# Where TensorE turns the rows and makes the lists of the expert units, in a layer with a linear recurrence and expert-choice routing

## The diff under test

`EARLY` goes. All units have their lists made inside layer 1 and copied by VectorE inside its loop over the tiles, from units 10 on again in psT, and ScalarE normalises the rows of unit u+1 behind the second weighing of unit u-1. TensorE turns the rows of unit u ahead of layer 2 of unit u-1, as units 1 to 8 did, and waits there for the copy of the list of unit u+1. Four groups of four units differ from this: in units 9 to 12 the list is made ahead of the first tile of layer 1, in 13 to 16 ahead of the fifth, in units 17 to 20 ahead of the first tile while the rows are turned ahead of the seventh tile of the layer 1 before, and in units 21 to 24 ahead of the first tile while the rows are turned behind the first tile of layer 2. The other units make the list ahead of the third tile.

```diff
@@ list_psum @@
             at = 2 * P + 8 * u
-            if u >= EARLY + LISTED:
-                return psum[2][:, 1, 0:VALS * CT]
             return psR[:, at:at + VALS * CT] if u <= LISTED else psT[:, 0, 0:VALS * CT]
@@ ScalarE @@
                     if u >= 1:
                         weigh(u - 1, 0)
-                    if EARLY <= u < NU - 1:
-                        normalise(u + 1)
                     for k in sums[2:]:
                         round_sum(k)
                     if u >= 1:
                         weigh(u - 1, 1)
-                    if 1 <= u < EARLY:
-                        normalise(u + 1)
+                        if u + 1 < NU:
+                            normalise(u + 1)
@@ VectorE @@
-                    if v and u >= EARLY:
-                        keep_list(dve, v)
                     for m in range(KH):
                         lo(u, m)
...
-                        if v and u < EARLY and m == (5 if late else 3):
+                        if v and m == (5 if late else 3):
                             keep_list(dve, v)
@@ TensorE, turn @@
-                        if u <= EARLY:
-                            pe.wait_ge(f_lc, u + LISTED)
+                        pe.wait_ge(f_lc, min(u + LISTED, NU))
@@ TensorE @@
+                LIST_AT = {"as before": 2, "list first": 0, "list late": 4, "turns in layer 1": 0, "turns in layer 2": 0}
+
+                def order_of(u):
+
+                    for first, last, order in ((9, 13, "list first"), (13, 17, "list late"), (17, 21, "turns in layer 1"),
+                                               (21, 25, "turns in layer 2")):
+                        if first <= u < last:
+                            return order
+                    return "as before"
+
@@ layer1 @@
-                        if v and u < EARLY and m == (5 if u == 0 or late else 2):
+                        if v and m == (5 if u == 0 or late else LIST_AT[order_of(u)]):
                             make_list(pe, v)
-                        if v and u >= EARLY and m == 3:
-                            pe.wait_ge(f_lc, v + 1)
+                        if m == 6 and order_of(u + 1) == "turns in layer 1":
+                            turn(u + 1)
@@ between_tiles @@
+                        if t == 0 and order_of(u) == "turns in layer 2":
+                            turn(u)
@@ the loop over the units @@
                 for u in range(NU):
-                    if 1 <= u <= EARLY:
-                        turn(u)
                     if u >= 1:
+                        if order_of(u) not in ("turns in layer 1", "turns in layer 2"):
+                            turn(u)
                         layer2(u - 1, between_tiles(u))
-                    if EARLY <= u < NU - 1:
-                        turn(u + 1)
-                    if EARLY <= u < NU - LISTED:
-                        make_list(pe, u + LISTED)
                     layer1(u)
```

More of the change, by code:

```diff
@@ L333, in adaln_kernel @@
         LISTED = 2
-        EARLY = E
         LOADS = tuple(range(E)) + tuple(range(E - 1))
```

## The program it belongs to

```python
x = x + ga * recurrence(layernorm(x) * (1 + ca) + sa)
h = layernorm(x) * (1 + cb) + sb
probs = softmax(h @ gate_w)                    # 4 x 2048 x 8
g, m = top_k(transpose(probs), 512)            # per batch and expert
xin = h[m]                                     # 512 rows a pair
y = gelu(xin @ w1[e]) @ w2[e]                  # 256 -> 1024 -> 256
out = scatter_add(g * y, m).astype(bfloat16)
x = x + gb * out
```

## Where the time went without the edit

| | |
|---|---|
| time, median of 3 | 1070.55 us (1067.2 to 1070.7) |
| the profiled execution: time, span | 1070.55 us, 1068.8 us |
| granted TensorE clock, mean | 0.994 |
| TensorE busy | 1038.3 us (97%) |
| ScalarE busy | 791.6 us (74%) |
| VectorE busy | 727.7 us (68%) |
| GpSimd busy | 459.8 us (43%) |
| layer 1 matmuls (L1970), 1536 | 365.3 us busy |
| layer 2 matmuls (L1940), 3072 | 358.8 us busy |

### One profiled run, no edit

One profiled execution on the slowest core, in us unless ns is written; L12 is line 12 of the kernel. 1 busy time (PEld: TensorE's weight loads), 2 busy tenths in 40 slices (PEclk: granted clock), 3 DMA queues, 4 the chain that ended last, 5 costly groups with the idle time before them and its releaser, 6 DMA issues.

```text
span 1068.8 us, 18744 instructions
## 1 busy us (share of the span) xinstructions
PE 1038.3 (97%) x6942; PEld 920.6 (86%) x6942; DVE 727.7 (68%) x1680; ACT 791.6 (74%) x1238; POOL 459.8 (43%) x422
## 2 busy tenths in 40 slices
PE   7989999999998999999999999999999999999998
PEld 6778888888877888899999999999999999998897
DVE  5588999998878888975445565455555544557746
ACT  3758888888577878777777776677777677777773
POOL 2034323323344444445554445554444555444474
PEclk8999999999999999999999999999999999999999
DMA  8065767443239454456333424545335344266863
GB/s 262 0 139 163 230 180 159 120 81 79 64 111 128 124 160 121 120 127 160 55 55 85 120 41 88 146 90 137 59 81 139 56 118 78 51 191 194 288 176 121
DMA packets 96891, 130.85 MB, mean 122 GB/s; under 512 B 17312, under 2 KB 82464, under 8 KB 95776
## 3 DMA queue, kind: packets, MB, share of 16 engines
q1 hardware_dynamic: 62960, 84.11, 25.0%
q0 software_dynamic: 33024, 44.75, 23.8%
q10 hardware_dynamic: 816, 0.79, 0.2%
HBM read 78.96 MB, written 42.27 MB: 113 GB/s over the span
## 4 chain that ended last, share of the span: by engine, by line
PE 81%; DVE 8%; ACT 6%; issue 4%; DMA 0%; POOL 0%; DVEq 0%; ACTq 0%; POOLq 0%
PE psum L1970 32%; PE psum L1940 29%; PE psum L1758 8%; PE psum L1866 4%; PE psum L1914 2%; PE psum L1777 2%; PE psum L1888 1%; DVE st L1244 1%; PE psum L431 1%; DVE w_raw L1497 1%; DVE hs L1308 1%; DVE hit L217 1%; PE psum L1811 1%; DVE x L1320 1%; ACT tx L1081 1%
## 5 line engine op out<-in xcount | busy, mean ns | idle before, releaser
L1970 PE MATMUL psum<-xT,w 128*128 128x512 f32 x1536 | 365.3, 395 | 1.8 <-DVE xT L1534 1.3
L1940 PE MATMUL psum<-w,hidT 128*128 128x256 f32 x3072 | 358.8, 277 | 1.3 <-DVE hidT L1547 1.3
L1940 PEld LDWEIGHTS psum<-w,hidT 128*128 128x128 f32 x3072 | 355.4, 188 | 3.7 <-DVE hidT L1547 1.7
L963 POOL DMA_INDIRECT ffn_rows<-rows_y,idx_cur x120 | 215.0, 1792 | 306.0 <-issue 248.3
L1970 PEld LDWEIGHTS psum<-xT,w 128*128 128x128 f32 x1536 | 284.3, 188 | 62.9 <-DVE xT L1534 1.7
L1547 DVE TENSOR_TENSOR hidT<-hf,hidT 128x512 fp32r<-128x512 f32 x256 | 176.0, 691 | 188.9 <-ACT hidT L1221 188.6
L1217 ACT ACTIVATE hf<-psum 128x512 f32<-128x512 f32 x256 | 152.9, 597 | 75.5 <-PE psum L1970 54.9
L453 POOL DMA_INDIRECT rows_in<-x_rows,idx_cur x128 | 131.4, 1027 | 85.9 <-DVE idx_cur L424 50.3
L1221 ACT ACTIVATE hidT<-hf 128x512 fp32r<-128x512 f32 x256 | 161.8, 632 | 8.2
L1119 ACT ACTIVATE rows_y<-psum,g_cur 128x256 f32<-128x256 f32 x124 | 51.9, 470 | 84.8 <-PE psum L1940 84.8
L413 DVE TENSOR_TENSOR place<-row_id,slot_u 128x1024 bf16<-128x1024 bf16 x64 | 76.3, 1222 | 1.1
(11 more groups left out here) (209 smaller groups left out, 1231.6 us busy)
## 6 DMA issues: line engine op xcount, KB each, us to landing
w_raw<-in_L_ffn_w SPq DMA_DIRECT2D x30, 1024.0 KB, 6.4
x_rows<-x SPq DMA_DIRECT2D x16, 516.0 KB, 4.0
x_buf<-in_L_attn_x SPq DMA_DIRECT2D x16, 512.0 KB, 6.1
ffn_rows<-scratch SPq DMA_DIRECT2D x8, 1024.0 KB, 8.0
x_buf<-bias_bc POOLq DMA_DIRECT2D x16, 512.0 KB, 7.7
scratch<-x_rows SPq DMA_DIRECT2D x12, 512.0 KB, 7.9
out_x<-scratch SPq DMA_DIRECT2D x12, 512.0 KB, 7.5
w_raw<-ffn_rows SPq DMA_DIRECT2D x12, 512.0 KB, 6.5
```

The source lines that it names most:

```text
L963: pool.indirect_dma_start(acc_dram[b], bass.IndirectOffsetOnAxis(ap=idx_cur[u % 4][:, t:t + 1], axis=0), rows_y[u % 2][:, t, :], None, com ...
L1940: ins = pe.matmul(y_tile(u, t), hidT[qs][:, k, t * P:(t + 1) * P], w2_s[n % 2][qm][:, k, :], start=(x_ == 0), stop=(x_ == len(terms) - 1))
L1970: ins = pe.matmul(h_bank(u, m), w1_s[n % 2][qs][:, k, m * P:(m + 1) * P], xT[qm][:, k, :], start=(x_ == 0), stop=(x_ == len(terms) - 1))
```

## Measured

Slower: a run takes 0.57% more time than it did.

The changed kernel took 1075.24 us (median of 4, 1074.52 to 1076.74) against 1069.62 us before (median of 4, 1067.2 to 1070.7): a ratio of 1.0057 (95% interval 1.0045 to 1.007). It is slower by about 5.6 us, and lies above the range that was given.

A forecast was written before the change was run, and what follows sets the result against it. The prediction took TensorE to bound the expert part, the only part changed. From 1070.55 us it took 3.2 us for list waits and added 1 us for late normalising: 1068.3 us, range 1064.5 to 1074.0 us.

The forecast's parts named there:

- TensorE bounds the part: Expert part: from unit 8 on TensorE's chain of waits holds only its own work, 23.27 us a unit.
- moving its blocks adds up to nothing where it is busy: TensorE's stream: moving a unit's transposes (0.87 us) and list (0.38 us) sums to zero except where TensorE waits.
- About 1 us in all for the 0.41 us that layer 2 of unit 7 had lost: 24 changed units: normalising (2.07 us) delays the first GELU, ScalarE catches up; 0 to 0.4 us in some, about 1 together.
- The rival of the forecast: 24 changed units lose 0.41 us each, transposes inside layer 2 cost 4 us: 1081 us; slower by over 0.5% had chance 0.13.
- The waits for the list in units 28 and 29 go: Units 28 and 29: the list, two tiles into layer 1, no longer holds that layer back; about 3 us back.
- Nothing added for the places inside a layer: Units 17 to 24: less time before the second layer or for the input path, counted as nothing.

## Review

### Why the prediction was wrong

**The main cause.** The changed kernel is 5.6 us slower because layer 2 of many units (96 matmuls of 128x256) falls to a slower steady pace, 117.8 instead of 113.3 ns a matmul, 11.31 instead of 10.90 us a layer: in 11 of the 23 layers from unit 8 on and in three quarters of two more. That is 5.2 of the 5.7 us between the two traces. The granted clock is 1.00 at both paces and no wait stands in the slow layers. With the transposes, and ScalarE's normalising with them, moved alone, so that transposes stand ahead of every layer 2, 21 layers ran at the slow pace and the kernel took 8.2 us more (1078.73 against 1070.55 us). With all transposes moved into layer 1 and the normalising as late, none was slow. With one 0.23 us matmul put between the transposes and layer 2 of the changed kernel, 15 of 16 such layers were fast, where 12 of the 16 had been slow.

**TensorE bounds the part, and moving its blocks adds up to nothing where it is busy.** The first half holds; the second is the step that failed. The prediction took the busy time of a block as its own, whatever stands ahead of it. The 0.42 us that a layer loses is busy time, and it came and went with the order of the blocks.

**About 1 us in all for the 0.41 us that layer 2 of unit 7 had lost.** This term was mis-sized by a factor of five: it came to 5.2 us. The 11.31 us stood in the trace of the kernel before, in unit 7, which has the order that the change gives to most units. (Unit 6 had it too, with its list made later, ahead of the sixth tile of layer 1, and took 10.90.) The prediction saw the row, and gave it a cause that would let it fade, ScalarE's late normalising. That cause is wrong. With the list alone moved and ScalarE's order untouched, 10 layers were slow; with all transposes in layer 1 and normalising late, none was. The rival of the forecast, 0.41 us in every changed unit, had the size right and about twice the count.

**The waits for the list in units 28 and 29 go, which gives back 3.2 us.** They went, and with the list alone moved the stretch from layer 2 of unit 27 to that of unit 31 took 92.76 us against 94.40. In the changed kernel it took 94.04 us. Two of the layers there are slow (0.8 us). In unit 29 ScalarE weighs behind the last sum that a DMA brings and then normalises for 2.07 us, and TensorE stops 1.5 us for the first GELU behind that; before, those 2.07 us lay ahead of a wait of 2.81 us for the same DMA. That is read from the two traces, and no run changed the normalising alone. Another stop of 0.7 us, inside layer 2 of unit 29, needs no late normalising: with ScalarE's order untouched and the list alone moved there were 1.1 us of it.

**Nothing added for the places inside a layer.** Nearly right. Inside layer 1 the transposes cost nothing and left layer 2 fast. Inside layer 2 they delayed the turned rows and with them VectorE, for which TensorE waited once, 0.8 us by the starts of the units, and left the slow pace in two of four units.

**What is shown of the cause, and what is open.** A first idea, that a layer 2 directly behind transposes is slow, fell: with the list alone moved, layer 2 stood directly behind layer 1 and was fast and slow by turns. And the same order of blocks gave both paces in the changed kernel (fast in unit 26, slow in unit 27). By what the traces show, the pace is a state that TensorE's stream carries from block to block: two executions, on two chips, with the same TensorE instructions up to unit 16 had the slow layers in even units in one and in odd units in the other. An order of blocks can lead back to 10.90 us each time (the kernel before), to 11.31 us each time (transposes alone moved) or from one to the other at each unit. What the state is in the hardware stays open. What the traces show of it in layer 1 is a beat of three intervals of weight loads (225, 230 and 231 or 232 ns). Wherever layer 2 began directly behind layer 1, it was slow if the last interval was the longest of the beat (22 layers in eight traces) and fast if it was one of the other two (116 layers). Why a phase of the beat leads to a pace is not shown, and neither is what takes its part behind transposes.

The Trainium skill, TensorE: Matmul & The Clock Gate, section "Step-by-step: what each phase is for", says that the gap between matmuls back to back is one cycle for each column, and puts about 2.5 ns of issue on top of it. By that a matmul of 256 columns at 2.4 GHz would take about 109 ns, an estimate from that page. The traces show 113.3 and 117.8 ns in the same code at the full granted clock, so here the measurements decide.

### What to carry to other kernels

When TensorE is the bound and never waits, compare the time of each kind of block over all its repetitions before moving blocks: a repetition that is longer by a few per cent, with no wait in it, may show a second steady pace, and the order in which it occurs is the one to avoid or to test. What sets it was not found here, so only a run tells whether an order keeps the fast pace; the order of small blocks, or a single small matmul between two of them, changed 4% of a layer's time. And a wait that a change removes can uncover the next one behind it: here 3.2 us of waits went and 2.1 us of others came.

### What the runs showed that was not expected

- Matmuls of 128x256 with a weight load each (fp32r) run at 113.3 or at 117.8 ns, whole layers of 96 at one or the other; 10.90 and 11.31 us a layer, at a granted clock of 1.00 in both.
- Layer 1 knows both paces too: ahead of the list in units 13 to 16 of the changed kernel 24 matmuls of 128x512 took 5.60 us, intervals of 233 to 234 ns, where the mean of the usual beat is 229. The difference is 4.4 ns a matmul, as in layer 2.
- One order of blocks repeated gave the slow pace in every second unit, with even units in one execution and odd units in another; in time that was 446.36 and, with one matmul of 0.23 us more, 446.57 us for the same stretch.
- The granted clock fell to 0.50 for 3.4 us behind stops of TensorE of 1.9 us (twice, all transposes in layer 1 and the list first) and of 2.6 us (the run with one matmul between); behind the stop of 1.5 us in the changed kernel it stayed at 1.00. With all transposes in layer 1 and the list third, it stayed at 1.00 behind stops of 1.8 and 2.3 us.
